# Issuing the maxima products of each cross-attention layer's first batch twice

### Which function is being tuned?

```python
q_c = q_c.reshape(B, N, NH, hd).transpose(0, 2, 1, 3)
k_c = k_c.reshape(B, S, NH, hd).transpose(0, 2, 1, 3)
v_c = v_c.reshape(B, S, NH, hd).transpose(0, 2, 1, 3)
c_attn_w = jax.nn.softmax(jnp.einsum('bhqd,bhsd->bhqs', q_c, k_c) * scale, axis=-1)
c_attn_out = jnp.einsum('bhqs,bhsd->bhqd', c_attn_w, v_c)
```

### What does the change do?

With `whole` set, a product is issued twice in a row with the same operands into the same bank; the second overwrites the first with the same values, and only the second signals. It is 21 more products in each of layers 1, 2 and 3, 63 in all. All waits stay where they were.

```diff
-                mm(ps[:, ring(r), 0:NC], rows, kh[n.parity][dims, chunk * NC:(chunk + 1) * NC], start=True, stop=True).then_inc(m_sum, 1)
+                for _ in range(2 if whole else 1):
+                    last = mm(ps[:, ring(r), 0:NC], rows, kh[n.parity][dims, chunk * NC:(chunk + 1) * NC], start=True, stop=True)
+                last.then_inc(m_sum, 1)
```

### Where does the old version spend its time?

The page is one execution under the profiler, slowest core; times in us unless marked ns, Lnnn a source line. Parts: engine busy times, 40 slices in busy tenths (PEclk is TensorE's granted clock), DMA queues, the critical chain, the costliest instruction groups (busy, mean ns, idle before and its releaser), DMA issues.

```text
span 1010.4 us, 22957 instructions
## 1 busy us (share of the span) xinstructions
PE 866.1 (86%) x9792; PEld 531.6 (53%) x9792; DVE 619.7 (61%) x1155; ACT 480.5 (48%) x682; POOL 466.8 (46%) x352
## 2 busy tenths in 40 slices
PE   3776778797799999998897999999889789999996
PEld 1445444443266666664442666666544246666663
DVE  5767637666867777642557666666344576666642
ACT  1243533251155555564442566666454236666652
POOL 4624224464637777730335266563124135666400
PEclk9767778999699999999897899999998969999997
DMA  5555434010202222250102043225210112232200
GB/s 166 224 150 162 135 117 169 10 37 1 76 2 77 79 77 52 52 194 28 47 1 76 6 102 95 78 48 174 63 47 1 46 32 78 78 79 68 69 6 10
DMA packets 33165, 76.14 MB, mean 75 GB/s; under 512 B 5576, under 2 KB 17960, under 8 KB 32424
## 3 DMA queue, kind: packets, MB, share of 16 engines
q1 hardware_dynamic: 31912, 68.53, 24.1%
q0 software_dynamic: 1152, 6.14, 1.6%
HBM read 40.64 MB, written 6.37 MB: 47 GB/s over the span
## 4 chain that ended last, share of the span: by engine, by line
PE 57%; DVE 31%; ACT 4%; DMA 4%; issue 3%; DVEq 0%; SPq 0%
DVE partmax L1376 17%; PE ps L772 9%; PE ps L433 6%; PE ps L761 5%; PE ps L729 4%; PE ps L435 4%; PE ps L434 4%; DMA val<-in_ctxN 4%; PE ps L776 3%; PE ps L789 2%; PE ps L556 2%; PE ps L874 2%; PE ps L736 1%; PE ps L608 1%; PE ps L617 1%
## 5 line engine op out<-in xcount | busy, mean ns | idle before, releaser
L1376 DVE TENSOR_REDUCE partmax<-ps 128x1 f32<-128x500 f32 x504 | 305.6, 669 | 94.7 <-PE ps L729 94.5
L1075 ACT ACTIVATE probT<-ps 125x896 f32<-125x896 f32 x288 | 249.1, 915 | 172.5 <-PE ps L761 172.3
L729 PE MATMUL ps<-kh,qsh 64*128 64x500 f16 (+1 forms) x504 | 151.7, 407 | 13.5 <-DVE partmax L1376 13.0
L761 PE MATMUL ps<-qdst,kst 97*125 97x224 f16 x1152 | 139.3, 264 | 3.8 <-issue 3.5
L761 PEld LDWEIGHTS ps<-qdst,kst 97*125 97x125 f16 x1152 | 122.5, 139 | 24.4 <-issue 10.6
L772 PE MATMUL ps<-probT,val 125*32 125x168 f32 x2304 | 129.5, 313 | 0.4
L729 PEld LDWEIGHTS ps<-kh,qsh 64*128 64x128 f16 (+1 forms) x504 | 38.1, 94 | 94.6 <-DVE partmax L1376 56.1
L776 PE MATMUL ps<-probT,val 125*32 125x56 f32 x2304 | 85.7, 213 | 0.0
L1627 POOL TENSOR_TENSOR qsl<-mask,ql 128x896 f16<-128x896 f16 x24 | 45.4, 1890 | 81.1 <-ACT probT L1014 81.1
L776 PEld LDWEIGHTS ps<-probT,val 125*32 125x32 f32 x2304 | 78.4, 110 | 7.1
L1599 POOL CAST kh<-krot 128x500 f16<-128x500 f32 x36 | 21.6, 601 | 119.8 <-ACT krot L1051 119.8
(11 more groups left out here) (274 smaller groups left out, 1518.2 us busy)
## 6 DMA issues: line engine op xcount, KB each, us to landing
ctx<-in_ctxT SPq DMA_DIRECT2D x24, 750.0 KB, 5.3
kst<-kh SPq DMA_DIRECT2D x192, 93.8 KB, 2.2
kst<-kl SPq DMA_DIRECT2D x96, 93.8 KB, 2.2
val<-in_ctxN SPq DMA_DIRECT2D x8, 750.0 KB
normed_context<-ropek POOLq DMA_DIRECT2D x8, 750.0 KB, 4.5
ctx<-normed_context SPq DMA_DIRECT2D x8, 750.0 KB, 4.4
wb<-in_w SPq DMA_DIRECT2D x1, 2053.5 KB, 15.6
wa<-in_w SPq DMA_DIRECT2D x1, 1932.0 KB, 11.2
```

The costliest lines, as they stand in the source:

```text
L729: mm(ps[:, ring(r), 0:NC], rows, kh[n.parity][dims, chunk * NC:(chunk + 1) * NC], start=True, stop=True).then_inc(m_sum, 1)
L761: last = mm(ps[0:KP, 2 * (kt % 2) + j // 2, (j % 2) * GQ:(j % 2 + 1) * GQ], kst[e][:, j, kt * KP:(kt + 1) * KP], qdst[e][:, j, :, :].rearr ...
L1075: A(probT[:, kt % PTS, :].rearrange("p (s c) -> p s c", s=2), ps[0:KP, 2 * (kt % 2):2 * (kt % 2) + 2, 0:2 * GQ], ACT.Exp, scale=SCALE).the ...
L1376: nc.vector.tensor_reduce(partmax[:, u * CH + chunk:u * CH + chunk + 1], ps[:, 8 - RING + r % RING, 0:NC], AX.X, ALU.max).then_inc(m_read, 1)
```

### What were the times without the change?

| what | value |
|---|---|
| profiled execution | 1012.21 us, span 1010.4 us |
| mean granted TensorE clock | 0.917 of full speed |
| busy share PE, DVE, ACT, POOL | 86%, 61%, 53%, 46% |
| reductions of line 1376 | 504, 305.6 us busy in all |
| PE's idle time before line 729 until such a reduction | 69.1 us |
| granted clock, layer 1: 240-257, 262-277, 279-310 us | 1.00, 0.50, 1.00 |
| granted clock, layer 2: 532-539, 542-562, 564-610 us | 1.00, 0.50, 1.00 |
| granted clock, layer 3: 800-807, 810-824, 826-850 us | 1.00, 0.50, 1.00 |
| spacing of back-to-back 128x500 products at clock 1.00 (480.24, 480.45, 480.66 us) | 0.21 us |
| first batch's maxima end, layers 1, 2, 3 | 272.78, 550.07, 818.01 us |
| PE's next product (line 736), layers 1 and 2 | 273.01, 550.30 us |

### What was expected?

VectorE was taken to bound the changed stage and TensorE the work after the maxima. 24.5 us at half speed x 0.43 = 10.5 us, less 2 us, gave 1006.4 - 8.5 = 998 us, range 992 to 1008.

### Did it help?

Faster: a run takes 0.74% less time than it did.

The changed kernel takes 1001.55 us (median of 20 runs, 993.37 to 1009.35), the kernel before 1009.25 us (median of 20, 1001.47 to 1013.16). The ratio is 0.9926, with a 95% interval of 0.9904 to 0.9948: 7.5 us, or 0.74%, faster. One of the 20 runs, the slow one at 1009.35 us, is left out of the ratio. The mean granted clock of the 20 runs is 0.946; of 23 further runs of the kernel before it is 0.920.

What follows compares the result with a forecast made beforehand.

Steps and rivals of the forecast that it cites:

- The stage is bound by VectorE and hides the second product: In the stage of 21 reductions at 0.59 us each, a pair of products at 0.42 us stays hidden; length unchanged.
- Doubling keeps the clock at 1.00: If pairs of products hold TensorE's clock at 1.00, the gain is 10.5 us, before 2 us is taken off.
- Where the clock fell, some 4 us into the stage: In each layer the clock falls to 0.50 some 4 us into the stage, returning only in the following batch.
- The price, 0.43 us for each us at half speed behind the stage: From maxima's end to third exponentials, layers 2 and 3 differ by 2.16 us for 5.0 us more at 0.50.
- 24.5 us of half speed: After the maxima, where TensorE is the bound, it works 5.9, 11.8 and 6.8 us at half speed.
- the 2 us taken off for those first steps: Deducted from 10.5 us for the first steps of each batch, where the chain also passes ScalarE, leaving 8.5 us.
- Half speed inside the stage costs nothing: The VectorE-bound stage keeps its length; only half speed after the maxima was priced, 24.5 us in all.
- The way to the other side: Clock falls in the stage anyway; pairs take 0.83 against 0.59 us, adding 4.4 us a layer; over 1% slower: 0.10.
- a clock that stays low into the batch: The clock falls in the stage and stays low behind it: 1006.4 + 13.2 = 1020 us.
- pairs that raise it midway: The clock falls in the stage, but the denser stage raises it midway; loss and gain nearly cancel.

### Why was the prediction right?

The main cause of the 7.5 us is TensorE's clock. With the products doubled it stays at 1.00 for most of the time in which it used to be at 0.50, so the score tiles behind each stage, where TensorE is the bound, run faster. The number that shows it: with the clock at 1.00 throughout, the section from the start of the maxima to the fourth pair of score tiles takes 25.43 to 25.45 us, in seven sections of four kernels; with the single products it takes 27.45 us, and 29.64 us where half speed lasts to 562 us in layer 2. The whole kernel came out at 0.9926 of the time before (0.9904 to 0.9948). It took 1001.55 us, where 998 us were forecast: the forecast started from 1006.4 us, the median of 3 runs, and 20 runs gave 1009.25 us.

- **The stage is bound by VectorE and hides the second product.** Right. The 21 reductions took 12.42 and 12.41 us in layers 2 and 3 before, and 12.42 us in both after. The limit lies close above: with three products in place of two the stages took 13.03 to 13.05 us.
- **Doubling keeps the clock at 1.00.** Right in the main; three falls of some 3 us each were left in the profile after. Windows that had 0.50 have 1.00 through the stages of layers 2 and 3. It is not the added instructions that do it: with a second product of 32 columns in place of 500 the kernel took 1.0008 of the time before (0.9982 to 1.0035). Nor is it the bank: with the second product sent to another bank, in the same order, the ratio was 0.9940 (0.9908 to 0.9971). The trace of before has a 0.20 us wait for a bank ahead of each product, and the clock fell in that stage. The Trainium skill, "TensorE: Matmul & The Clock Gate", section "A second HAM failure mode: psum-queue depth-cycling", describes a kernel that cycles through PSUM banks and in which the short idle times between groups of matmuls make the clock swing between its two levels; this trace agrees.
- **Where the clock fell, some 4 us into the stage.** Right in layer 2 only. Counted from the first reduction it fell after 1.4, 4.0 and 2.3 us (261.75, 541.65 and 807.9 us), in layer 1 behind 2.6 us in which TensorE idled after its first three products.
- **The price, 0.43 us for each us at half speed behind the stage, was too high.** It was the difference of layers 2 and 3, taken where TensorE alone is the bound. Measured against sections with no fall, layer 3 lost 15.05 - 13.03 = 2.02 us in 7.0 us of half speed (0.29 us per us), and layer 2 lost 17.22 - 13.02 = 4.2 us in 12.1 us (0.35). A likely reason, which no run separates, is that the first tiles of a batch also pass VectorE and ScalarE, whose steps keep their length (0.59 us a reduction, 1.73 us a pair of exponentials). So the 10.5 us that this price gave for 24.5 us of half speed were too much, and the 2 us taken off for those first steps were right in kind: against the profile before, three sections without a fall are worth 84.55 - 76.33 = 8.2 us, beside the 8.5 us forecast. That the two are so close is in part luck. The 11.8 us at half speed read for layer 2 came from one long execution: with layer 2 unchanged and only layer 1 doubled, that section took 27.47 us and not 29.64 us. Against three sections of 27.45 us the whole worth is 6.1 us. The Trainium skill, same page, section "Terms", puts the penalty at the throttled time times one minus the clock share, which is 0.5 us per us at half speed. By that figure, as an estimate, the 24.5 us at half speed that were counted behind the three stages before would cost 12.2 us; the sections show 8.2 us.
- **Half speed inside the stage costs nothing.** The sum rightly counted only the half speed behind the stage. The run with 32 columns shows it: its clock came back within the stage, and its sections still took 27.43 to 27.47 us.
- **The way to the other side: the clock falls in the stage all the same, and a pair is too slow for its reduction.** It did happen, in layer 1 of the profiled execution, behind 1.97 us in which TensorE idled. It was priced at 4.4 us a layer if it lasted, and it cost 0.73 us (13.14 against 12.41 us): the half speed ended after some 3 us, where with single products it had gone on for 17 us. Two outcomes had been named for this case, a clock that stays low into the batch, at 1020 us, and pairs that raise it midway, so that loss and gain nearly cancel. It was the milder one: in all, that section of layer 1 took 27.64 us, 0.19 us more than before.

Open is the rest of the timed gain. The sections of the two profiles differ by 5.0 us, by 2.9 us if each section before is put at 27.45 us, and the timed gain is 7.5 us (5.2 to 9.7). With each product issued three times the sections of the profile were 1.0 us shorter than three of 27.45 us, at a timed gain of 5.1 us. Part of it may lie outside the sections: from the fourth pair of layer 3 to the end the span is 173.8 us in the profile of the change and in three others with layer 3 doubled, 176.9 to 177.3 us in the three with layer 3 as before or with an extra product of 32 columns, but 177.5 us with each product issued three times. No run settles whether the change has a part in it.

Open is also how the rest of the falls are placed. With the second product sent to another bank behind the signal that releases VectorE, and the last one left single, the clock held in the stages of layers 2 and 3, fell once behind the stage of each layer, and the ratio was 0.9992 (0.9960 to 1.0025). Leaving the last product single alone gave 0.9961 (0.9925 to 0.9997) with no fall behind two of the three stages. So it is not excluded that the later signal has a part in where the clock falls. The early signal was not tried by itself with all 21 doubled, since the next writer of the operands waits for the last signal alone, so a product behind it would race with that writer.

### What carries over to other kernels?

Where TensorE is paced by another engine and the granted clock falls to 0.50, look at what runs next: if TensorE bounds the stage behind, extra products of full width in the slack of the paced stage can pay (with 32 of the 500 columns they did not), here 7.5 us of 1009 for 63 products whose results are thrown away. Keep the extra work under the pacing engine's time (0.42 us under 0.59 us was hidden, 0.63 us was not), and count as gain only the half speed that lies on TensorE-bound work, at 0.29 to 0.35 us per us here. Judge such a change by timed runs and by the length of the sections concerned, not by the difference of two profiled spans.

### What did the runs show of the hardware?

- The same instructions meet a different clock from one execution to the next. The section of layer 1 with the products doubled took 27.64 us in the profile of the change and 25.43 us in that of the kernel that doubles layer 1 alone, and the unchanged part ahead of it ended between 257.78 and 264.15 us.
- Once down, the clock came back after some 3 us with pairs of products (259.4 to 262.2 us at 0.50, 262.6 to 270.9 us at 1.00), and not within a stage of some 10 us with single ones, whose half speed lasted from 262 to 279 us in layer 1. With single products and an extra one of 32 columns it came back within the stage of layer 2, after some 3 us (539.6 to 542.8 us at 0.50, 543.2 to 546.2 us at 1.00).
- A higher mean clock alone is no gain. With the 32-column product it rose from 0.920 to 0.926, and with the extra products behind the signal to 0.937, at ratios of 1.0008 and 0.9992. In the profile of each, the half speed that went away lay for a good part in stages that VectorE bounds. Above that the two went together: 0.941, 0.943, 0.944 and 0.946 came with ratios of 0.9961, 0.9949, 0.9940 and 0.9926.
